# GpSimd's low part waits for VectorE's low part of the granule before it

**Profiler page.** How to read it: one execution, slowest core, us unless ns; L and a number is a source line. 1 busy time by engine, 2 the same in 40 slices (tenths; PEclk the granted TensorE clock), 3 DMA queues, 4 the chain that set the end, 5 groups by cost and what they waited for, 6 DMA issues and landing times. The chain is left out here.

```text
span 2948.5 us, 53367 instructions
## 1 busy us (share of the span) xinstructions
PE 2713.9 (92%) x17732; PEld 2635.9 (89%) x17732; DVE 2394.1 (81%) x2721; ACT 1524.9 (52%) x2261; POOL 2264.5 (77%) x1376
## 2 busy tenths in 40 slices
PE   0599998999999999899989999999999999999998
PEld 0599998999999899899989998998999999999996
DVE  3499998987899799978879997997878778777872
ACT  1355554555555555555545555555555555555552
POOL 6388887887878778877877877877888778777873
PEclk9799999999999999999999999999999999999999
DMA  4544444355444444445534444444544444444430
GB/s 124 116 118 109 110 119 105 104 129 129 111 114 114 110 111 114 114 114 125 126 103 112 115 110 109 113 114 115 118 128 125 111 119 114 109 123 118 118 103 22
DMA packets 420338, 332.83 MB, mean 113 GB/s; under 512 B 209462, under 2 KB 336630, under 8 KB 419939
## 3 DMA queue, kind: packets, MB, share of 16 engines
q1 hardware_dynamic: 415055, 326.44, 42.9%
q0 software_dynamic: 4992, 2.57, 0.7%
HBM read 306.96 MB, written 21.89 MB: 112 GB/s over the span
## 5 line engine op out<-in xcount | busy, mean ns | idle before, releaser
L445 POOL TENSOR_TENSOR z_low<-z_full,z_high 128x768 fp32r<-128x768 f32 (+3 forms) x1216 | 2094.6, 1743 | 611.0 <-ACT z_high L479 590.6
L479 ACT ACTIVATE z_high<-z_full 128x768 fp32r<-128x768 f32 (+3 forms) x1600 | 1257.9, 792 | 1138.0 <-DVE z_full L645 589.5
L645 DVE TENSOR_TENSOR z_full<-x_spread,hidden_repeated 128x768 f32<-128x768 f32 x1280 | 1171.4, 947 | 183.1 <-issue 87.0
L747 PE MATMUL acc_C<-weights,z_high 128*128 128x400 f32 (+1 forms) x3968 | 1191.7, 367 | 44.7 <-DVE z_low L658 39.0
L747 PE MATMUL acc_A<-weights,z_high 128*128 128x400 f32 (+1 forms) x3968 | 1185.0, 365 | 30.2 <-DVE z_low L658 26.8
L749 PE MATMUL acc_C<-weights,z_low 128*128 128x200 f32 (+1 forms) x3968 | 1011.9, 255 | 0.0
L749 PE MATMUL acc_A<-weights,z_low 128*128 128x200 f32 (+1 forms) x3968 | 1011.6, 255 | 0.0
L658 DVE TENSOR_TENSOR z_low<-z_full,z_high 128x768 fp32r<-128x768 f32 (+1 forms) x384 | 832.1, 2167 | 56.4 <-ACT z_high L479 56.4
L747 PEld LDWEIGHTS acc_C<-weights,z_high 128*128 128x128 f32 (+1 forms) x3968 | 745.7, 188 | 75.0 <-DVE z_low L658 44.9
L747 PEld LDWEIGHTS acc_A<-weights,z_high 128*128 128x128 f32 (+1 forms) x3968 | 745.0, 188 | 51.1 <-issue 43.0
L749 PEld LDWEIGHTS acc_C<-weights,z_low 128*128 128x128 f32 (+1 forms) x3968 | 758.6, 191 | 0.0
(11 more groups left out here) (54 smaller groups left out, 458.5 us busy)
## 6 DMA issues: line engine op xcount, KB each, us to landing
hidden_repeated<-hidden_dram_B SPq DMA_DIRECT2D x320, 240.0 KB
hidden_repeated<-hidden_dram_A SPq DMA_DIRECT2D x320, 240.0 KB
x_shifted<-x_transposed_dram SPq DMA_DIRECT2D x192, 273.0 KB
x_repeated<-x_transposed_dram SPq DMA_DIRECT2D x384, 120.0 KB
hidden_dram_B<-hidden_transposed SPq DMA_DIRECT2D x256, 32.0 KB
hidden_dram_A<-hidden_transposed SPq DMA_DIRECT2D x256, 32.0 KB
x_repeated<-x_transposed_dram SPq DMA_DIRECT2D x128, 60.0 KB
x_three_times<-x_transposed_dram SPq DMA_DIRECT2D x192, 39.0 KB
```

Of the source, the lines that this page charges most:

```text
L445: pool.tensor_tensor(zl[0:k, s, 0:n, :], zf[0:k, s, 0:n, :], zh[0:k, s, 0:n, :].bitcast(f32), ALU.subtract).then_inc(low_pool, 1)
L479: act.activation(zh[0:k, s, 0:n, :], zf[0:k, s, 0:n, :], ACT.Copy).then_inc(zh_done, 1)
L645: dve.tensor_tensor(zf[:, s, :, :], xps[:, 0:J, :], hr[:, k % HR_SLOTS, q % 2, :].unsqueeze(1).to_broadcast([P, J, COLS]), ALU.mult).then_ ...
L747: pe.matmul(acc[kind][:, e, 0:2 * UNITS], high, weights[0:k_high, w, :], start=(q == 0 and u == 0), stop=False)
```

**Starting point.**

| what | value |
|---|---|
| median of three runs | 2953.24 us |
| the profiled execution's own time | 2950.31 us |
| its span | 2948.5 us |
| TensorE (PE) busy | 2713.9 us, 92% |
| VectorE (DVE) busy | 2394.1 us, 81% |
| GpSimd (POOL) busy | 2264.5 us, 77% |
| ScalarE (ACT) busy | 1524.9 us, 52% |
| matmuls in the stretch from 130 to 2915 us (windows) | 17528 |

**Task.**

```
z   = einsum('bmd,bnd->bmnd', x, hidden).reshape(B, -1, D)   # products of all field pairs
cur = relu(einsum('bcd,co->bod', z, W_i) + b_i)              # 200 units
hidden, direct = cur[:, :100], cur[:, 100:]                  # the last layer keeps all as direct
...
result = sum over d of concat(direct)                        # [B, 400]
y = relu(relu([result, dense] @ W1 + b1) @ W2 + b2) @ W3
```

**Change tried.** Ahead of each of its low parts, GpSimd looks at the granule just before it in the order of the work. If that granule's low part is VectorE's, GpSimd waits until VectorE has finished it. In a turn this is so for 6 of GpSimd's 19 low parts. No arithmetic and no other order changes.

```diff
                 key = kind, i, q
                 n0, s = Z[key], slot_of(*key)
                 pool.wait_ge(zh_done, n0)
+                if n0 > 1 and Z_KEYS[n0 - 2] in LOWD:
+
+                    pool.wait_ge(low_dve, LOWD[Z_KEYS[n0 - 2]])
                 if n0 > SLOTS:
 
                     pool.wait_ge(pe_used, n0 - SLOTS)
```

**Forecast.** The prediction took TensorE, unevenly fed, to bound the kernel. Of 72 us saved at its better rate it counted 63, allowing for GpSimd's holds: 2953 - 63 = 2890 us, range 2850 to 2935 with 8 chances in 10.

**After the run.** Change in run time: -2.8%.

The changed kernel takes 2871.65 us (median of four runs, 2870.83 to 2877.08) against 2954.62 us before on the same chip: a ratio of 0.9721, 95% interval 0.9705 to 0.9738, 83 us less. The profiled execution has a span of 2875.3 us; TensorE is busy 2699.8 us in it, VectorE 2196.2 us and GpSimd 2175.9 us.

The account below looks back on a forecast made before the run.

Parts of the forecast that it names:

- VectorE is shut out until GpSimd stops: VectorE's low parts: started during a run of three GpSimd low parts, one took 5.29 us, ending 0.83 us after the run.
- The right to start the next granule first is what makes the runs: GpSimd's low parts: its freedom to start the next granule first makes the runs; the change takes that away.
- Some 300 of the 467 us of excess would go: VectorE's 384 low parts: 832.1 us against 365 at 0.95 us each; some 300 us of the excess should go.
- 72 us by the rate of the better stretch: TensorE from 130 to 2915 us: at 3230 matmuls in 500 us it would take 2713 us, not 2785.
- the yardstick: TensorE's 17528 matmuls from 130 to 2915 us, taken at the better rate of 3230 in 500 us: 72 us saved.
- Nine us taken off for holds of GpSimd: GpSimd's added waits: because of some holds, only 63 of the 72 us saving were counted.
- The case in which each hold takes 1.8 us and GpSimd sets the pace: GpSimd's waits: 691 us of holds exceed its idle time by 80 us, about 3030 us; slower had chance 0.08.

**Why the prediction was right.**

**The main cause.** GpSimd runs two, three or four low parts in a row, and a low part of VectorE that falls into such a row stands still until the row ends. 63 times in the kernel before, this lasted over 4.3 us; these are the long stops. VectorE starts its low part only some five us before TensorE starts on it, so a stop of 5.2 to 6.5 us used up all of that: TensorE was idle 57.8 us just before the granules of 59 such stops. The change makes GpSimd let VectorE's low part go ahead of the row. It leaves one long stop, and TensorE's idle time, span less busy, falls from 234.6 to 175.5 us. These 59.1 us are most of the 73.2 us between the two profiled spans. The other 14.1 us are TensorE's busy time (2713.9 to 2699.8 us), and they belong to the same stops: matmuls that otherwise overlap did not overlap there, and with that the delay at the 59 places is 71.6 us. That the stops are the cause, and not the wait as such, is shown by three runs: the same wait on a low part that had long ended left the time at 2951.20 us beside 2952.29; the wait at only the three places where the long stops lay gave 2875.74 us; and a wait that came one granule later, which cut the long stops to 10 but took only 104 us off VectorE's low parts, gave 2872.52 us.

**VectorE is shut out until GpSimd stops: right.** 247 of the 315 low parts that began inside one of GpSimd's runs ended 0.78 to 0.86 us after its end. Cut to 24 elements for each partition, where it takes 0.17 us alone, a low part still took 5.16 us and ended 0.05 us after the run.

The Trainium skill ("SBUF — State Buffer", section "Who interferes with whom") says that a VectorE instruction with two SBUF inputs contends with a GpSimd instruction that reads SBUF, for a port pair that is locked and not shared. The trace agrees: the low parts waited whole runs out, while VectorE's products, with one operand in PSUM, took 947 ns on average before and after. The page (section "SBUF: two separate sides") gives the lock to the one that starts first, for its whole instruction. Here GpSimd kept VectorE out over three or four in a row; this measurement goes further than the page, and decides.

**The right to start the next granule first is what makes the runs: not so.** After the change GpSimd makes more runs of three than before (199 against 150); VectorE is now nearly always ahead of them and not in them. The prediction does not name what stood ahead of the stops that cost time: GpSimd also gathers embeddings for later chunks, 0.96 us at a time. 62 of the 63 long stops began within 2.8 us of the start of a gather, and no stop in the turns from 2 to 61 without gathers was longer than 2.62 us. That a gather makes GpSimd late, so that its low parts then follow on each other just when VectorE arrives, is a reading of the trace; no run moved the gathers.

**Some 300 of the 467 us of excess would go: too much, and the wrong currency.** The prediction took 0.95 us as the time of each of VectorE's 384 low parts without a stop, which leaves an excess of 467 us. 203 us went (832.1 to 629.3 us), since GpSimd may still be busy with an earlier granule when VectorE arrives: 200 of the low parts still met a single one of GpSimd's. It did not matter: with the wait one granule later, a cut of 104 us was as good as one of 203. What pays is that no stop outlasts VectorE's lead.

**72 us by the rate of the better stretch: right, and for a reason that was not seen.** The prediction took the 3230 matmuls from 2000 to 2500 us as the rate of a TensorE that is fed. That stretch has no long stop at all in the kernel before, and no gather of GpSimd either, the last of which was at 1990 us; the 500 us ahead of it have 33 gathers and 18 long stops. So it was luck in part that a clean stretch was at hand. After the change both run at that rate, 3232 and 3246. (The window of the yardstick holds 17518 matmuls by the trace, not 17528, which would make it 73 us.)

**Nine us taken off for holds of GpSimd: not needed.** The profile after shows 255.4 us of GpSimd's waiting for VectorE, 0.67 us for each of 384 waits, but the idle time before GpSimd's low parts is 627.9 us in all, about as before (611.0 us): its waiting for ScalarE's high parts fell from 590.6 to 279.5 us. So the holds mostly took time in which GpSimd had nothing to do anyway. The case in which each hold takes 1.8 us and GpSimd sets the pace did not come. A fall of 63 us was forecast and one of 83 measured: nine us of the difference are those holds, and 11 the part by which the fall exceeds the 72 of the yardstick.

**What fell.** A stop does not cost time by its length alone. With VectorE's low parts cut to 24 elements for each partition and no wait, 58 long stops remained and the kernel took 2880.15 us, where over 2915 had been expected: VectorE came to the stops earlier against TensorE, and TensorE was idle only 2.3 us before the granules of the 56 among the turns 2 to 61. GpSimd's own low parts were 85 us shorter in this run, so by itself it would allow that these bring the gain. They are not needed for it: the late wait and the wait at three places left those low parts at 2066.8 and 2074.4 us, near the 2094.6 of before, and won 80 and 78 us.

**What stays open.** With six products in a turn computed twice under the change, VectorE was busier than before the change (2453.1 against 2394.1 us) and the kernel took 2906.89 us, 35 us more than without them and 47 less than before. So VectorE's load counts beside the stops, and how much of the gain comes from its being lighter was not separated; by the delay of 71.6 us at the stops, little of the 73.2 us is left for anything that does not act through them. A hold of GpSimd for some other reason than VectorE's low part was not tried, nor was moving the gathers.

**What to carry to other kernels.**

Where VectorE and GpSimd both read two SBUF operands, look at the longest instruction of the group and not at its mean: an engine that is mostly early enough pays only for the stops that outlast its lead. A wait that makes the engine with idle time yield just before such a place costs little. Sum the idle time of the bottleneck right before the granules concerned; here that number, 57.8 us, was close to the 59.1 us of idle time that the change took away. And see what the other engine did just before the long stops: here 62 of 63 came right behind a gather.

**What the runs showed of the hardware.**

- GpSimd's instructions in a run overlap: the three low parts of the run of 5.46 us took 1.86 us each, the third beginning 0.06 us before the second ended. VectorE did not get in between, though its low part had begun during the first.
- The length of the held instruction hardly matters for when it gets in: 0.95 us of work ended 0.83 us after a run, 0.17 us of work 0.05 us after one.
- VectorE's low parts also slow GpSimd: its 1216 low parts took 2094.6 us, and 2009.1 us with VectorE's cut to 24 elements.
